# Moving a row scaling on VectorE and eight transposes on TensorE inside the Mamba step

## The edit

In VectorE's list for step i, the split of norm 2's rows (batch i-1) now stands ahead of the scaling of norm 3's rows (batch i-2). In TensorE's list, the first two up products of the MLP stand ahead of the eight transposes of norm 3's rows, and the other products behind them. No instruction is added, removed or resized; the steps i = 0 and 1, which have no batch i-2, keep their order, and so does the work behind the loop.

```diff
@@ VectorE, the loop over steps
             for i in range(BATCHES):
                 j = i - LAG
                 gate_product(i)
+                if i > 0:
+                    norm2_split(i - 1)
                 if j >= 0:
                     norm3_rows(j)
-                if i > 0:
-                    norm2_split(i - 1)
                 gate_split(i)
                 gate_tails(i)
@@ TensorE, the loop over steps
                 else:
+                    mlp_up(i - 1, range(0, 2))
                     if j >= 0:
                         turn4(j, i)
-                    mlp_up(i - 1, range(0, HC - 1))
+                    mlp_up(i - 1, range(2, HC - 1))
                     if j >= 0:
                         branch(j, i)
                     mlp_up(i - 1, (HC - 1,))
```

## The computation

```python
# per batch x: (512, 256)
xn = layernorm(x)                                        # norm 1
g, gg = split(silu(xn @ gate_w + gate_b))
u, Bm = xn * g @ state_w + state_b, gg @ state_w + state_b
delta = softplus(mean(xn @ state_w + state_b))
y = scan(h -> exp(-delta) * h + delta * Bm * u)
x1 = x + y @ out_w + out_b
x2 = layernorm(x1)                                       # norm 2
v = x + x1 + gelu(x2 @ mlp_w1 + mlp_b1) @ mlp_w2 + mlp_b2
z = layernorm(v)            # norm 3, with the expert block's own norm folded in
abel = gelu(z @ abel_w + abel_b); logits = z @ moe_gate_w + moe_gate_b
# then: top-2 routing, experts, three rotations, gated mix, last norm
```

## Where the time went without the edit

| what | value |
| --- | --- |
| median of three executions | 778.42 us |
| the profiled execution: its own time / span of its records | 779.97 / 778.1 us |
| TensorE matmul busy, whole span | 663.2 us (85%) |
| VectorE busy, whole span | 590.6 us (76%) |
| ScalarE busy, whole span | 448.9 us (58%) |
| stretch 310 to 355 us (one step of the pipeline): TensorE / VectorE / ScalarE / GpSimd busy | 42.92 / 40.17 / 27.15 / 18.28 us of 45 |
| granted TensorE clock in that stretch | 1.00 of full speed |
| steps that hold `turn4` inside the loop | 6 (i = 2 to 7) |

### One profiled run, no edit

The page is one execution under the profiler, slowest core; times in us unless marked ns, Lnnn a source line. Parts: engine busy times, 40 slices in busy tenths (PEclk is TensorE's granted clock), DMA queues, the critical chain, the costliest instruction groups (busy, mean ns, idle before and its releaser), DMA issues. The chain is left out here.

```text
span 778.1 us, 16230 instructions
## 1 busy us (share of the span) xinstructions
PE 663.2 (85%) x4681; PEld 492.7 (63%) x4682; DVE 590.6 (76%) x1649; ACT 448.9 (58%) x868; POOL 247.1 (32%) x295
## 2 busy tenths in 40 slices
PE   4899579999999999989998998799999999998000
PEld 4786345648474664747465766688888898887000
DVE  5836887889897988989789977467677676775493
ACT  3124357573846647374765453576767667675287
POOL 2000202120806335170615534034343333434142
PEclk9899789999999999999999999799999999999555
DMA  4603424243463636335663661454433444220783
GB/s 136 206 0 103 68 81 78 86 67 106 168 135 113 123 123 124 124 96 135 219 137 113 189 234 66 138 153 139 134 113 123 150 145 139 88 76 17 242 274 135
DMA packets 81776, 99.11 MB, mean 127 GB/s; under 512 B 7729, under 2 KB 71868, under 8 KB 81597
## 3 DMA queue, kind: packets, MB, share of 16 engines
q1 hardware_dynamic: 65308, 68.81, 28.0%
q0 software_dynamic: 16416, 29.67, 16.1%
HBM read 62.42 MB, written 33.68 MB: 124 GB/s over the span
## 5 line engine op out<-in xcount | busy, mean ns | idle before, releaser
L1733 POOL DMA_INDIRECT scratch_ys<-ye,place x78 | 83.0, 1064 | 161.2 <-ACT ye L1779 149.3
L58 PE MATMUL bank<-words 128*128 128x512 bf16 (+1 forms) x576 | 109.6, 345 | 3.5 <-DVE logits L990 1.6
L58 PE MATMUL up<-xe_s,words 128*128 128x256 bf16 x936 | 110.9, 276 | 1.1 <-DVE xe_s L1870 1.1
L58 PE MATMUL down<-words,h_s_e 128*128 x936 | 110.2, 274 | 0.8 <-DVE yb L1854 0.8
L58 PEld LDWEIGHTS up<-xe_s,words 128*128 x936 | 92.7, 99 | 12.8 <-issue 1.5
L58 PEld LDWEIGHTS down<-words,h_s_e 128*128 128x128 bf16 x936 | 91.3, 98 | 13.4 <-issue 1.1
L58 PE MATMUL bank<-xn_s,mlp_w 128*128 128x512 bf16 x384 | 87.4, 384 | 2.2 <-DVE xn_s L724 2.2
L468 POOL DMA_INDIRECT scratch_zs<-rows,pos x64 | 75.5, 1179 | 40.2 <-DVE pos L1040 21.5
L58 PEld LDWEIGHTS bank<-words 128*128 128x128 bf16 x576 | 55.5, 98 | 50.9 <-issue 5.5
L58 PE MATMUL bank<-mlp_w,shared 128*128 128x256 bf16 x768 | 86.4, 273 | 0.0
L58 PEld LDWEIGHTS bank<-mlp_w,shared 128*128 128x128 bf16 x768 | 75.1, 98 | 10.2
(11 more groups left out here) (239 smaller groups left out, 1191.5 us busy)
## 6 DMA issues: line engine op xcount, KB each, us to landing
xr<-scratch_zs SPq DMA_DIRECT2D x39, 264.0 KB, 2.9
words<-scratch_ys SPq DMA_DIRECT2D x16, 514.0 KB, 8.8
scratch_abel<-staged SPq DMA_DIRECT2D x8, 514.0 KB, 4.8
abel_all<-scratch_abel SPq DMA_DIRECT2D x8, 514.0 KB, 5.9
x_in<-in_x SPq DMA_DIRECT2D x8, 512.0 KB, 5.0
words<-in_out_b_row SPq DMA_DIRECT2D x8, 512.0 KB, 3.6
x_res<-in_mlp_b_row SPq DMA_DIRECT2D x8, 512.0 KB, 3.6
words<-in_x POOLq DMA_DIRECT2D x8, 512.0 KB, 7.9
```

Of the source, the lines that this page charges most:

```text
L58: last = nc.tensor.matmul(dst, lhs(a, k), rhs(b, k), start=start and n == 0, stop=stop and n == total - 1)
L1733: nc.gpsimd.indirect_dma_start(out=ys_dram[:, :], out_offset=bass.IndirectOffsetOnAxis(ap=place[:, k, s:s + 1], axis=0), in_=ye[:, k % 2, ...
```

## A guess before measuring

TensorE was taken to bound the loop, computing 42.9 of 45 us a step. Six filled waits of 1.2 us, 7.4 us, less a little for GpSimd, took 7.2 off 778.4 us: 771.2 us, range 768.5 to 775.5 us.

## Measured

New time over old: 0.9908, so faster.

The changed kernel takes 771.34 us (median of six executions, 771.26 to 774.24) against 779.84 us of the kernel before (six, 777.66 to 780.21): a ratio of 0.9908, with a 95% interval of 0.9888 to 0.9928. The profiled execution took 771.26 us, and the span of its records is 769.3 us. Of these six times four lie within 0.2 us, and two are 773.50 and 774.24 us; nothing here shows why.

A forecast was written before the change was run, and what follows sets the result against it.

The forecast's parts named there:

- TensorE waits 1.2 us a step for norm 3's rows, and the change fills that wait: Behind the step-size product: TensorE's six waits, 7.4 us in all, get filled by the first two up products, some 2.7 us.
- Norm 2's split fits into VectorE's wait for GpSimd's root; norm 3's rows end 0.3 us later and are still in time: On VectorE: the split moves into a 1.63 us wait; scaling ends near 333.6 us, before TensorE's transposes at about 334.8 us.
- ScalarE starts gelu at the end of its table load, 1.5 us earlier: On ScalarE: gelu starts at 335.04 instead of 336.66 us; later gelus come about 1.5 us earlier and don't take gain back.
- The sum: six steps by 1.2 us of TensorE's wait, 7.4 us, less a little for GpSimd: Over the loop's six steps: 7.4 us of filled waits, slightly reduced, so 778.4 less 7.2 gives 771.2 us.
- GpSimd leaves the next norm 1's root about half a microsecond of slack: On GpSimd: indirect transfer issues don't move with the gelus, leaving the next norm's root only about half a microsecond of slack.
- What follows in a step moves with these chains: Later in each step: the remaining work hangs on the gelus and VectorE's gate splits, about 1.5 us earlier, and moves along.
- The short wait for the tails of the turned rows stays: On TensorE, later in each step: the wait of 0.6 us a step was expected to remain.
- The way to a slower kernel: transposes that come too late for ScalarE's copies: Transposes over 1 us later delay branch products 2 us in six steps: about 783 us; chance of slower by over 0.3%: 0.04.

## Looking back

### Why the prediction was right, and where it missed

**The main cause.** The kernel became 8.5 us faster (779.84 to 771.34 us). In the profiles 7.5 us of it come from the six pipeline steps that the change touches, and about 1 us from the granted clock in a later part. The steps are shorter because ScalarE's first gelu starts 1.5 us earlier in each of them: 4.44 us behind the start of the step-size product instead of 5.96 us in the mean. From the first gelu on, the step runs along a chain through ScalarE: gelus and copies, which free the three banks of the up products, the copies of the turned rows, VectorE's tails of them, the branch products, the last up product. These links are read from the timeline and the kernel's lists. Its length is measured: 13.0 to 13.1 us to the state products, plus TensorE's wait for the logits at its end, in each of the five steps of every kernel that does not delay the gelus on the way, whether TensorE idles before it or not. That the early gelu brought the gain was shown by holding the first gelu back with 1.8 us of repeated work on ScalarE while TensorE's and VectorE's new order stayed: 781.29 us, nothing left of the gain (ratio to the kernel before 1.0010, 0.9991 to 1.0029), although TensorE's wait ahead of the up products stayed filled. With VectorE's new order alone the first gelu starts nearly as late (6.22 us in the mean, 6.25 us with the gelu held back) and TensorE's wait is there, about 1.5 us a step; the steps are the same length (45.13 and 45.08 us).

**TensorE waits 1.2 us a step for norm 3's rows, and the change fills that wait.** Right, as an observation: six waits, 7.4 us in all, went to none. It takes both halves of the change. With VectorE's new order alone the wait grew to 8.9 us and the kernel took 782.06 us; with TensorE's new order alone it waited 11.0 us for norm 2's split in its place, and the kernel took 780.04 us.

**Norm 2's split fits into VectorE's wait for GpSimd's root; norm 3's rows end 0.3 us later and are still in time.** Right. In the step read they end 3.06 us behind the start of the step-size product (328.94 - 325.88), against 2.71 us before (333.32 - 330.61), and the transposes start 0.82 us after that.

**ScalarE starts gelu at the end of its table load, 1.5 us earlier.** Right, and this was the term that counts: 6.05 to 4.44 us in the step read.

**The sum: six steps by 1.2 us of TensorE's wait, 7.4 us, less a little for GpSimd.** This is the step that missed, though the time came out. TensorE's idle time was taken as the price of a step and the gelus only as something that would not take the gain back. The price is the start of the gelu: 5.96 - 4.44 = 1.52 us a step, about 9 us in six. That TensorE's waits are not the price showed in the kernel with TensorE's order alone: it waited 3.6 us more than the kernel before at the start of its six steps, and its steps were no longer (44.67 against 44.75 us in the mean of five), since its gelus start 0.3 us earlier. The larger gain was hidden by a give-back that was put too low: the way from the first gelu to the state products went from 13.36 to 13.74 us, all of it TensorE's longer wait for the logits (1.9 us in five steps). Net, 1.18 us a step, which looks like the 1.2 us forecast and is the difference of two other numbers. There was luck in the time as well: the forecast of 771.2 us took 7.2 us off 778.4 us, the median of three executions. The kernel before takes 779.84 us in the median of six, so the measured gain is 8.5 us, of which the steps have 7.5 us. The lower start and the microsecond of the clock, neither of them forecast, about cancel.

**GpSimd leaves the next norm 1's root about half a microsecond of slack.** Right in kind, too generous in size. The root was late: VectorE waited 1.8 us for it in three steps, 1.0 us in one of them, and TensorE's wait for the logits behind it, in five steps together, grew from 1.6 to 3.5 us. With that root alone moved ahead of GpSimd's last indirect transfer the logits wait fell to 0.5 us and the kernel took 768.38 us (0.9856 of the kernel before, against 0.9908 for the change). The slack was worked out with a root that takes 1.03 us, as in the trace before; behind the change it took 1.55 us and once 2.15 us (last section). In the step read it starts at 339.30 us, and VectorE is free at 340.55 us: with 1.03 us it would have ended 0.2 us ahead of that by this estimate, with 1.55 us it made VectorE wait 0.40 us. The rest of the wait for the logits came from VectorE's scaling of norm 1's rows behind the root: it took 1.39 us in a step with the root moved ahead, 1.48 and 1.81 us in two steps of the changed kernel.

**What follows in a step moves with these chains.** Right: from the state products to the next step-size product 25.43 us before and 25.39 us after.

**The short wait for the tails of the turned rows stays.** Right, 2.9 us before and after. It is part of ScalarE's and VectorE's chain, which is why it did not shrink when TensorE came earlier.

**The way to a slower kernel: transposes that come too late for ScalarE's copies.** It did not happen with two products ahead, as the copies start behind the second gelu. It is real, though: with five products ahead ScalarE waited 1.45 us for the transposed rows, TensorE waited 8.2 us in six steps for the third gelu, and the kernel took 778.77 us.

**Outside of the sum.** About 1 us of the 8.8 us between the two profiled spans is the granted clock in the folding of the expert weights: the same sixteen products took 5.36 us at 0.69 of full speed in the one and 3.72 us at 1.00 in the other. The steps themselves account for 7.5 us of it. Of the profiles of all seven kernels five have 3.72 us there and two 5.30 and 5.36 us, whatever the order of the lists.

### What to carry to other kernels

An engine that is busy for 95% of a step need not be what paces it. Before pricing a wait on it, look for a second engine whose chain starts behind that wait, here gelus that free three banks, and price the earlier start of that chain. Two cheap tests tell them apart: an order that lengthens the wait but starts the chain earlier, and repeated work that holds the chain back while the wait stays filled. The second alone could also make a chain late that had slack, so set the step's length against the chain's start over several kernels.

When one engine's queue moves earlier, the slack of its neighbours has to be worked out against what the operations will overlap in the new order, not with their durations in the old one.

### What the runs showed of the hardware

GpSimd's root of four columns took 1.03 us before, and 1.55 us in two read steps and 2.15 us in a third after the change, on the same operands. Only its place against VectorE's operations moved. In the kernel before it ran beside an operation that reads one operand from PSUM and one from SBUF, and ended as the one that reads two SBUF operands began:

```profile
344.41 1.28 DVE L980 TENSOR_TENSOR staged<-bank,staged 128x512 bf16<-128x512 f32 x2
...
344.63 1.03 POOL L408 TENSOR_TENSOR rs<-rs,neg_half 128x4 f32<-128x4 f32 x1
...
345.61 1.28 DVE L927 TENSOR_TENSOR shared<-shared 128x512 bf16<-128x512 f32 x2
```

In the changed kernel, in the step at 240 us, it fell right behind the start of that pair:

```profile
251.53 1.28 DVE L927 TENSOR_TENSOR shared<-shared 128x512 bf16<-128x512 f32 x2
251.57 2.15 POOL L408 TENSOR_TENSOR rs<-rs,neg_half 128x4 f32<-128x4 f32 x1
...
253.82 1.81 DVE L720 TENSOR_SCALAR words<-x_in,mv,rs 128x256 f32<-128x256 f32 x4 [1.00 <-POOL rs L408]
...
257.09 5.34 PE L58 MATMUL bank<-words 128*128 128x512 bf16 x24 [1.47 <-DVE logits L990]
```

The pair ends at 252.81 us, and the root 0.91 us behind it, at 253.72 us, about as if it had begun only then. In the two steps that follow, it started as close behind the pair's start (0.03 us in the step at 325 us) and took 1.55 us. With TensorE's new order alone, VectorE's list as before, one root fell 0.04 us behind the start of the pair too (211.78 and 211.74 us), and took 2.15 us. Over the five steps of all seven kernels there is no exception: the 31 roots that began beside the operation that reads PSUM took 1.01 to 1.04 us, the four that began right behind the start of the pair 1.55 us or 2.15 us. In the step at 240 us VectorE then waited 1.00 us, and TensorE 1.47 us behind it, the longest of its logits waits. With the root moved earlier it ran beside the subtraction that reads PSUM again (338.43 us, with that one from 338.21 to 339.49 us), and took 1.03 us.

The Trainium skill, "SBUF — State Buffer", section "Who interferes with whom", states that a VectorE instruction with two SBUF inputs contends with a GpSimd instruction that reads SBUF. The same page of the Trainium skill, section "Summary: rules for kernel authors", states that the second of the two to issue is fully blocked until the first finishes. The 2.15 us agree with that, for a root blocked by both of the pair; the 1.55 us would be a block by the first of the pair alone, which these rows do not settle, as spans on GpSimd are rough. That the later one is blocked is the Trainium skill's account; what the runs show is where the root began and how long it took.

The time up to the first touched step, in which no kernel differs, ranged from 151.03 to 153.22 us over the seven profiled executions. So two profiles are better compared from that step on than by their whole spans; why it varies stays open.
